# Barriers, early row loads and the queue of one store in a five-stage transformer kernel

**Trace summary.** One profiled execution on the slowest core, in us unless ns is written; L12 is line 12 of the kernel. 1 busy time (PEld: TensorE's weight loads), 2 busy tenths in 40 slices (PEclk: granted clock), 3 DMA queues, 4 the chain that ended last, 5 costly groups with the idle time before them and its releaser, 6 DMA issues.

```text
span 3660.3 us, 53064 instructions; the slowest of 8 cores (3614.6 to 3660.3 us)
## 1 busy us (share of the span) xinstructions
PE 3215.1 (88%) x19394; PEld 1566.1 (43%) x19394; DVE 1260.4 (34%) x2239; ACT 869.9 (24%) x1324; POOL 1084.1 (30%) x977
## 2 busy tenths in 40 slices
PE   6877785798944999999999968999479999999998
PEld 2433442344422544444444524444234444444445
DVE  2355543444422223222222224445222223222221
ACT  1211112555630111111111114666211111111111
POOL 4255535444310222222222124444111221212212
PEclk9998997899977999999999988999789999999999
DMA  9644477788557343444333254564552121221211
GB/s 162 144 139 148 150 195 137 137 170 169 138 140 222 84 92 85 99 102 93 86 76 81 61 129 99 155 161 132 190 198 87 64 75 61 84 87 65 74 51 65
DMA packets 341328, 428.68 MB, mean 117 GB/s; under 512 B 208594, under 2 KB 243666, under 8 KB 340050
## 3 DMA queue, kind: packets, MB, share of 16 engines
q1 hardware_dynamic: 290098, 324.61, 30.9%
q0 software_dynamic: 38512, 70.27, 12.5%
q10 hardware_dynamic: 12464, 30.41, 2.5%
HBM read 298.06 MB, written 167.77 MB: 127 GB/s over the span
## 4 chain that ended last, share of the span: by engine, by line
PE 72%; DMA 10%; DVE 4%; POOL 4%; issue 3%; SPq 3%; ACTq 2%; ACT 2%; DVEq 0%; POOLq 0%
PE m_pu L61 34%; PE m_pd L61 17%; PE a_pr L61 10%; PE p_yp L61 4%; PE a_sc L61 4%; SPq L61 3%; DMA p_x<-xin 2%; ACTq L61 2%; DMA a_qT<-a_qn 2%; PE a_av L61 1%; DVE p_st L61 1%; DMA swo<-fwo 1%; POOL a_t L61 1%; DMA xfb<-p_xf 1%; ACT a_pT L61 1%
## 5 line engine op out<-in xcount | busy, mean ns | idle before, releaser
L61 PE MATMUL m_pu<-wA,m_w1b 128*128 128x512 bf16 (+3 forms) x4752 | 981.2, 367 | 0.0
L61 PEld LDWEIGHTS m_pu<-wA,m_w1b 128*128 128x128 bf16 x4752 | 462.6, 98 | 491.6
L61 ACT ACTIVATE wA<-m_pu,m_b1c 128x512 bf16<-128x512 f32 (+5 forms) x396 | 262.5, 663 | 1632.3 <-PE m_pu L61 1515.0
L61 PE MATMUL m_pd<-m_w,m_h 128*128 128x512 bf16 x2208 | 508.4, 380 | 13.7 <-DVE m_xr L61 13.7
L61 PE MATMUL a_pr<-wA,w1a 128*128 128x512 bf16 x1744 | 446.4, 399 | 28.3 <-DVE a_t L61 15.4
L61 ACT ACTIVATE a_pT<-a_sc,a_nb 128x1024 bf16<-128x1024 f32 (+1 forms) x344 | 364.1, 1101 | 318.7 <-PE a_sc L61 318.7
L61 DVE SCALAR_TENSOR_TENSOR m_h<-m_pu,m_b1c,wA 128x512 bf16<-128x512 f32 (+3 forms) x288 | 207.4, 721 | 658.7 <-ACT wA L61 658.7
L61 PE MATMUL m_pu<-wA,w1a 128*128 128x512 bf16 (+3 forms) x1440 | 305.1, 374 | 27.1 <-DVE m_h L61 25.3
L61 PEld LDWEIGHTS m_pd<-m_w,m_h 128*128 128x128 bf16 x2208 | 214.2, 98 | 262.7 <-issue 17.4
L61 POOL TENSOR_TENSOR m_xr<-m_xr,m_b2r 128x1024 f32<-128x1024 f32 x69 | 162.0, 2349 | 505.5 <-DMA m_xr<-xbsp 357.6
L61 DVE TENSOR_TENSOR a_t<-a_pr,a_tm 128x512 f32<-128x512 f32 x288 | 185.5, 687 | 365.8 <-ACT a_sq L61 309.5
(11 more groups left out here) (94 smaller groups left out, 2715.5 us busy)
## 6 DMA issues: line engine op xcount, KB each, us to landing
p_x<-xin SPq DMA_DIRECT2D x39, 512.0 KB, 9.7
xfsp<-p_xf SPq DMA_DIRECT2D x39, 512.0 KB, 2.8
a_xr<-xfsp SPq DMA_DIRECT2D x35, 512.0 KB, 6.9
xasp<-a_xr SPq DMA_DIRECT2D x35, 512.0 KB, 3.4
m_xr<-xasp SPq DMA_DIRECT2D x35, 512.0 KB, 5.9
xlsp<-m_xr SPq DMA_DIRECT2D x35, 512.0 KB, 2.9
a_xr<-xlsp SPq DMA_DIRECT2D x35, 512.0 KB, 6.5
xbsp<-a_xr SPq DMA_DIRECT2D x35, 512.0 KB, 2.9
```

Source lines behind the costliest of these rows:

```text
L61: ins = getattr(h, meth)(*args, **kw)
```

**Timings so far.**

- time, median of 3 runs: 3659.36 us (3648.88 to 4114.47)
- profiled execution: time / span: 3661.82 us / 3660.3 us
- mean granted TensorE clock of the slowest core: 0.943
- TensorE busy: 3215.1 us (88%)
- VectorE, GpSimd, ScalarE busy: 1260.4, 1084.1, 869.9 us
- 116 to 550 us (block attention): TensorE busy: 348.95 of 434 us
- 1020 to 1165 us (first attention to first MLP): TensorE busy: 49.43 of 145 us
- 2113 to 2205 us (first MLP to second attention): TensorE busy: 56.49 of 92 us
- 2560 to 2686 us (second attention to second MLP): TensorE busy: 59.52 of 126 us
- 512 KB load `p_x<-xin`, issue to landing, median of 39: 9.7 us
- 512 KB load `m_xr<-xasp`, median of 35: 5.9 us
- 512 KB store `xfsp<-p_xf`, issued by SyncE, median of 39: 2.8 us

**Reference program.**

```python
x = x + block_attn(layernorm(x))           # causal inside blocks of 128 rows
x = x + stack(layernorm(x))                # two layers:
def layer(x):
    q, k, v = split(shift_token(x) @ wqkv)
    q, k = rotary_xpos(l2norm(q) * qs, l2norm(k) * ks)
    x = x + local_attention(q, k, v) @ wo  # own and previous window of 512
    h = layernorm(shift_token(x)) * lg + lb
    a, g = split(h @ w1 + b1)
    return x + (a * gelu(g)) @ w2 + b2
```

**Change tried.** The barrier between stages makes TensorE wait for VectorE and ScalarE alone. The float32 store of the normalised rows (`xfsp`) is issued by GpSimd instead of SyncE. `attn_rows` becomes a generator that is paced through the last group instead of being issued in one piece. The first two row loads of `mlp_rows` are issued before the last group's scores. The first part of the first layer's `w1` is converted beside the first attention, and the load of the first `w1` part is issued by ScalarE after the last scores, in both layers. The MLP's constants wait no longer includes `b2r`, and its zero fills go from VectorE to GpSimd, ahead of `prep(0)`.

```diff
@@ phase
-                marks = [(s, s.count) for s in self.esem.values()]
+                marks = {e: (s, s.count) for e, s in self.esem.items()}
                 moved = [(s, s.count) for n, s in self.dslots.items() if n not in early]
                 for e in ENGINES:
-                    p.waits(e, [m for m in marks + (moved if e != "tensor" else []) if m[1] > 0])
+                    over = list(marks.values()) + moved
+                    p.waits(e, [m for m in ([marks["vector"], marks["scalar"]] if e == "tensor" else over) if m[1] > 0])
@@ attn_rows
                     t.full = self.dma("sync", t.t, self.inp["tab"][j * 128:(j + 1) * 128, :], f"tb{j - b_lo}",
                                       need=list(need) + t.free)
+                yield 1
@@ phase1, out_rows
-                self.xf_tok[j] = dma("sync", self.xfsp[j * 128:(j + 1) * 128, :], f.t[:], f"sf{j % 2}",
+                self.xf_tok[j] = dma("gpsimd", self.xfsp[j * 128:(j + 1) * 128, :], f.t[:], f"sf{j % 2}",
                                      need=[a])
@@ phase1
-            if g == NG - 1:
-                self.attn_rows(0, [0, 1], [rel[-1]])
-            weave(main(g), 17 + (9 if g else 0), side, 4 * 1250.0)
+            ahead = self.attn_rows(0, [0, 1], [rel[-1]]) if g == NG - 1 else iter(())
+            weave(paced(main(g), ahead, 2), 17 + (9 if g else 0), side, 4 * 1250.0)
@@ attn
-            for c in paced(itertools.chain(*seq), pieces, 7):
+            for c in paced(itertools.chain(*seq), pieces, 6):
...
-        jobs = [("w1", 0, 2), ("w1", 0, 3), ("w2", 0, 0), ("w2", 0, 1)] if li == 0 else []
+        jobs = [("w1", 0, 0), ("w1", 0, 2), ("w1", 0, 3), ("w2", 0, 0), ("w2", 0, 1)] if li == 0 else []
...
                 done = [(self.esem[e], self.esem[e].count) for e in ("tensor", "gpsimd")]
-                self.w1a_tok = self.load_w1("sync", li, 0, self.w1a[:].rearrange("p (g n) -> p g n", g=8), done)
+                w1_due = done
...
             if g == NG - 1:
-                beside = paced(beside, self.mlp_rows(m_next, 0), 1)
+                rows = self.mlp_rows(m_next, 0)
+                next(rows)
+                next(rows)
+                beside = paced(beside, rows, 1)
             weave(scores(g), m_cost, beside, s_cost)
             if g == NG - 1:
-                for _ in beside:
-                    pass
+                self.w1a_tok = self.load_w1("scalar", li, 0, self.w1a[:].rearrange("p (g n) -> p g n", g=8), w1_due)
@@ mlp
-               dma("sync", b1c[:], self.inp["b1pc"][li], "c2"),
-               dma("sync", b2r[:], self.inp["b2r"][li], "c3")]
+               dma("sync", b1c[:], self.inp["b1pc"][li], "c2")]
+        t_b2 = dma("sync", b2r[:], self.inp["b2r"][li], "c3")
@@ mlp, both
-                self.attn_rows(b_lo, [1, 2], up_done)
-            for _ in down(gi):
+            rows = self.attn_rows(b_lo, [1, 2], up_done) if ahead else iter(())
+            for _ in paced(down(gi), rows, 2):
                 yield 1
@@ mlp
+        z.append(op("gpsimd", "memset", h3_of(21, 0, 512), 0.0))
+        if skip:
+            z.append(op("gpsimd", "memset", sap(h3.t, 0, [[512, 16], [1, skip]]), 0.0))
+            z.append(op("gpsimd", "memset", sap(wide, 13312, [[512, 5], [1, skip]]), 0.0))
         for _ in prep(0):
             pass
-        z.append(op("vector", "memset", h3_of(21, 0, 512), 0.0))
...
```

More of the change, by code:

```diff
@@ L1264, in residual @@
                      need=b.free + [src_tok[j]])
-            b.full = op("gpsimd", "tensor_tensor", b.t[:], b.t[:], b2r[:], ALU.add, need=[ld] + t_c)
+            b.full = op("gpsimd", "tensor_tensor", b.t[:], b.t[:], b2r[:], ALU.add, need=[ld, t_b2])
             if final:
@@ L1326, in mlp @@
         load_weights(())
+        z.append(op("gpsimd", "memset", h3_of(21, 0, 512), 0.0))
+        if skip:
+            z.append(op("gpsimd", "memset", sap(h3.t, 0, [[512, 16], [1, skip]]), 0.0))
+            z.append(op("gpsimd", "memset", sap(wide, 13312, [[512, 5], [1, skip]]), 0.0))
         for _ in prep(0):
             pass
-        z.append(op("vector", "memset", h3_of(21, 0, 512), 0.0))
-        if skip:
-            z.append(op("vector", "memset", sap(h3.t, 0, [[512, 16], [1, skip]]), 0.0))
-            z.append(op("vector", "memset", sap(wide, 13312, [[512, 5], [1, skip]]), 0.0))
         for gi in range(len(groups)):
```

**Estimate beforehand.** The prediction took TensorE (busy 88% of the span) as the bound, with gains only where it stands still: -18, -5, -28, -13.7 and -10 us against +9 us, about -66 us, giving 3594 us, range 3550 to 3640 us.

**After the run.** Run time stayed within half a per cent, down by 0.34%.

The change makes the kernel a little faster: the ratio of the times after to before is 0.9966, with a 95% interval of 0.9952 to 0.9980, about 12 us. The plain medians of all runs, 3644.53 us after and 3712.84 us before, also hold runs in which part of the chip ran at a lower clock; the ratio leaves those out. The profiled execution of the changed kernel took 3633.23 us.

What follows compares the result with a forecast made beforehand.

Steps and rivals of the forecast that it cites:

- both go early now: First MLP seam: row load and first weights' load leave the queue early, -28 us; second seam's row load moves ahead, -10 us.
- conversion and late weights together: Added conversion traffic in the first attention stage and first weights loaded later: perhaps +9 us.
- 2 us in each of nine periods: Block attention: input loads start earlier with the stores on GpSimd, 2.8 us saved, put at 2 us per period, -18 us.
- the cost on GpSimd: Block attention: GpSimd pays four more issues of 0.48 us, partly on the chain.
- the mechanism that the forecast named for a slower time: Block attention: 512 KB stores take 7.3 us in GpSimd's queue, normalisations wait, +131 us; slower by over 2%: chance 0.04.
- The shorter barrier: First seam into the window attention: TensorE no longer waits 11.6 us for GpSimd's last rows, -5 us.
- the three buffers: First seam into the window attention: only three projection buffers are free, limiting the gain to -5 us.
- The seam into the second attention: Into the second attention: the residual no longer stands behind eight transposes, -13.7 us.

**Why the prediction was wrong.**

The forecast was 3594 us, 66 us less than the 3660 us of the profile before, with a range of 3550 to 3640 us. The kernel became about 12 us faster, a fifth of what was forecast: its profiled run took 3633 us, and its median over all runs, 3644.53 us, lies above the range. TensorE was indeed what bounds the kernel, and the gains did come where it stood still. The gains and losses below are differences in the start times of the same matmuls, as medians over the cores; they sum to 14.8 us. So 51 us of the expected gain did not come, 36 of them at the two seams into the MLPs, where 38 us were forecast and 1.8 us came (8.4 - 6.6, with the cost of the later weights in it).

- **The main cause: at the two seams into the MLPs the rows of the next stage came no earlier.** The forecast took it that "both go early now", the row load and the first weights, and counted 28 and 10 us. At the first seam TensorE's standstill in the last attention scores became 14.6 us shorter (36.9 to 22.3 us), the projections behind it 6.8 us longer and the start of the MLP 0.6 us shorter, a gain of 8.4 us. At the second seam these were 4.8 us shorter, 7.9 us longer and 3.5 us longer, a loss of 6.6 us. The row loads were placed earlier in the program, but SyncE's queue works in order, and they stood directly behind the last group's residual loads in both kernels: on core 1 these were issued at 1015.38 us and the rows at 1018.32 us before, at 1011.04 and 1014.00 us after. With the early issue alone undone the kernel kept its gain (ratio to the kernel before 0.9944). With the first two row loads issued a whole group of scores earlier, and the multiplication shown below moved to just before the row statistics, both standstills all but went (36.9 to 2.7 us and 17.6 to 2.4 us), and the ratio went from 0.9966 to 0.9878, about 32 us. From the kernel before on core 1, SyncE's queue and GpSimd's load of the first weights (start us, us, operation, what, count):

```profile
1015.38 2.89 SPq L61 DMA_DIRECT2D a_xr<-xfsp  x4
1018.32 40.30 SPq L61 DMA_DIRECT2D xa<-xasp  x5
...
1017.88 1.00 POOL L61 DMA_DIRECT2D w1a<-fw1p  x1 [11.46 <-PE a_sc L61]
```

VectorE's timeline of the changed kernel at the first standstill shows how a late row stops TensorE (start us, us, operation, what, shapes, count, idle time before and what ended it):

```profile
1012.58 0.43 DVE L61 TENSOR_TENSOR a_ot<-a_av,a_rd 128x256 bf16<-128x256 f32 x1
1032.86 0.48 DVE L61 TENSOR_SCALAR xa<-xa,flag_t 1x512 f32<-1x512 f32 x1 [19.85 <-DMA xa<-xasp]
...
1035.02 1.27 DVE L61 BATCH_NORM_STATS2 mst<-xa 128x6 f32<-128x512 f32 x2
...
1037.10 0.42 DVE L61 TENSOR_TENSOR a_ot<-a_av,a_rd 128x256 bf16<-128x256 f32 x1
```

VectorE waits 19.85 us for the row load with an instruction, the multiplication of one row by a flag, that only the next stage needs. The division of the attention output, which would free TensorE's accumulator, stands behind it until 1037.10 us. From 1025 to 1032 us of that wait the core's DMA moved 24 GB/s, after 267 GB/s in the 2 us before, so by then other traffic no longer held the load up.

- **What did shorten the standstill was the moved weights load, and it cost as much elsewhere.** In the kernel before, GpSimd's direct conversion load of the first weights began at 1017.88 us on core 1, just ahead of the row loads. With the first weights alone put back to their old place and form (loaded before the last scores, converted directly in the first layer, with the old pacing), the first standstill was 36.9 us again, as before, against 22.3 us. But the load now runs after the last scores, beside the last transposes of the attention output. On core 1 these took 10.75 and 11.29 us on the chain, against 4.34 and 5.52 us before: the projections that wait for them lost 6.8 and 7.9 us. With the load back, these stretches were -0.3 and +0.8 us from the kernel before. The conversion of the weights beside the first attention, with the denser pacing, made that stage about 6.0 us longer (+3.3 us from the kernel before, against -2.7 us without it). The forecast had counted 9 us for conversion and late weights together; they cost 20.7 us (6.0 + 6.8 + 7.9). In total, moving the first weights gained nothing that can be measured: with it undone the ratio was 0.9956, against 0.9966. The Trainium skill says in "Trainium Kernel Development and Optimization", section "Key Constraints", that DMAs issued from SyncE, ScalarE and GpSimd all run on the same 16 DMA engines and interleave; this case's trace agrees, since SyncE's transposes that took 10.75 us landed at 1082.80 us, and ScalarE's load beside them, issued at 1066.45 us, at 1082.36 us.

- **The block attention gained 7.3 us, not 18.** The mechanism was right: the input loads start spread and land after 6.1 us instead of 9.7 us. The forecast put the gain at 2 us in each of nine periods; 0.8 us came. The mis-sized term is the cost on GpSimd, which was put at a part of 0.48 us for each issue. The bf16 store now follows the 512 KB store in the same queue, and the normalisation that reuses the buffer waits for it. In the changed kernel GpSimd's wait is this (for what, us in total, times, longest us):

```profile
POOL p_xf L61 <- DMA xfb<-p_xf: 37.9, 13, 5.7
```

It was 10.7 us before, and 11.8 us with the store alone put back on SyncE. That is the mechanism that the forecast named for a slower time, at a fraction of the 131 us that it would have cost there. With the store back the block attention took 11.5 us longer than in the changed kernel, 4.2 us longer than in the kernel before, and the ratio was 0.9981. So the store's place is worth some 7 to 12 us in this stage; the cores of one kernel lie 12 us and more apart in it.

- **The shorter barrier gained nothing.** TensorE no longer waits 11.6 us for GpSimd's last rows, and 5 us were counted. These are the instructions of the changed kernel at that seam (start us, us, engine, operation, what, shapes, count, idle time before and what ended it):

```profile
535.00 5.34 PE L61 MATMUL a_pr<-wA,w1a 128*128 128x512 bf16 x24 [3.19 <-DVE p_rs L61]
549.32 0.60 ACT L61 ACTIVATE a_sq<-a_pr 128x512 f32<-128x512 f32 x1 [31.24 <-DMA xfb<-p_xf]
...
551.89 0.48 DVE L61 TENSOR_REDUCE a_nb<-a_qsk 128x2 f32<-128x128 f32 x2 [17.24 <-DMA a_qsk<-qsk]
...
555.63 14.66 PE L61 MATMUL a_pr<-wA,w1a 128*128 128x512 bf16 x56 [15.29 <-DVE a_t L61]
```

TensorE fills its three projection buffers by 540.34 us and then stands for 15.29 us, because ScalarE and VectorE, which empty them, still wait for the last stores and for a small load behind the barrier. On the chain of the kernel before, the last such store (4.76 us) and the same small load (2.52 us) ended the seam too:

```profile
561.22 4.76 DMA xfb<-p_xf
...
566.74 2.52 DMA a_qsk<-qsk
```

So 24 matmuls moved to an earlier time and the rest waited as before: on core 1, counted from matmul 2530, which is four matmuls ahead of the seam, the first projection started at 4.2 instead of 12.6 us, and the 25th at 24.9 instead of 24.5 us. The seam took 2.4 us longer. The forecast named the three buffers as the limit and still counted a gain. The old barrier was not put back alone.

- **The seam into the second attention came as forecast.** The residual load no longer stands behind eight transposes: 13.7 us were expected, the stretch is 11.5 us shorter, and TensorE's wait for the residual fell from 13.7 to 0.8 us. No run put this part back alone; the stretch was 11.5 to 13.6 us shorter in all five kernels that have it.

**What to carry to other kernels.**

A load that is placed earlier in the program is not earlier on the chip unless its queue is free by then: look at what stands ahead of it in the queue, and at what the first instruction that needs it holds up on its own in-order engine. Before counting the release of one engine from a barrier, ask which engines empty its buffers and what they still wait for. A transfer that is moved out of one standstill lands beside something else, so look for what is on the chain there.

**What the runs showed of the hardware.**

A load of a single row of 2 KB stood long in SyncE's queue. At the first MLP seam the first row block comes in three DMAs, of 128 half rows, of 127 half rows and of the one that is left, and the queue's longest entry there is the last, the one-row load. From the trace of the kernel before on core 1, and then of the changed kernel on the same core, the entries of these loads (count, ns in the queue: least, median, most, first and last start us):

```profile
L61 SPq DMA_DIRECT2D xa<-xasp x8: 364/517/22995, 1018.3 to 1109.5; - x8
```

```profile
L61 SPq DMA_DIRECT2D xa<-xasp x9: 359/440/5030, 1014.0 to 1117.7; - x9
```

The one-row load held the queue for 23.0 us before, 5.03 us after the change, and 9.93 us with the first weights put back. In that last kernel the next load, of the second block over 128 partitions, held it for another 11.00 us, so the standing is not the single row's alone. At the second MLP seam, where the block comes in one DMA over 128 partitions, the first two loads held it 1.53 and 1.36 us on that core before.

The tail of these loads moved one packet at a time. On core 1 of the changed kernel the load of the second block, which the multiplication on VectorE waits for, was issued at 1020.27 us and landed at 1032.76 us. From 1023 to 1025 us the core's DMA moved 267 GB/s. From 1025 to 1032 us it moved 24 GB/s: 85 packets, 83 of them of 2 KB, about 0.083 us apart, at a busy share of 0.07 of the 16 DMA engines. At the second seam, without such a split block, the load on the chain landed after 8.77 us and not 12.49 us. The Trainium skill says in "DMA: Bandwidth & Descriptors", section "Why a DMA increments its semaphore by 16 and not by 1", that a transfer over 127 partitions runs on one of the 16 DMA engines. The trace fits that: 0.07 is about one engine in sixteen. That the packets are those of the 127 rows, and that the second block's load waited behind them, is not shown, since the trace does not name a packet's load, and loading the block in another way was not tried.
